# A two-block graph attention kernel: first head's rows spread by TensorE, Relu after the next exponential, and four norm buffers with two bank pairs for the turns

### What is the reference?

```python
def layer(x, src, dst, W1, a_src1, a_dst1, b1, heads, c, W2, a_src2, a_dst2, b2):
    h = gat(x, W1, a_src1, a_dst1, b1, heads, c, concat=True)
    return gat(elu(h), W2, a_src2, a_dst2, b2, 1, 768, concat=False)

def gat(x, W, a_src, a_dst, b, heads, c, concat):
    h = (x @ W).reshape(N, heads, c)
    al_s, al_d = (h * a_src).sum(-1), (h * a_dst).sum(-1)
    e = leaky_relu(al_s[src] + al_d[dst], 0.2)
    ex = exp(e - segment_max(e, dst)[dst])
    alpha = ex / (segment_sum(ex, dst)[dst] + 1e-16)
    out = segment_sum(alpha * h[src], dst)
    return (out.reshape(N, -1) if concat else out.mean(1)) + b

x = layernorm(x + layer(x, src, dst, ..., heads=8, c=96))      # first block
# the second block adds each node's edge to itself
x = layernorm(x + layer(x, src_and_self, dst_and_self, ..., heads=4, c=512))
```

### Which lines change?

For head 0 both kinds of rows are spread by TensorE and copied out, and the source rows of head 1 are loaded without waiting for head 0's maxima. ScalarE's Relu of the previous head's features is issued after the next step's exponential instead of before it. In the first block's second layer the norm has four buffers; turns use bank pair 2, 3 or 6, 7 by turns; output tiles 4 to 9 use bank pairs 0 and 4; turns and scores follow one output tile later and in twos; tile 8 is turned right after tile 9's products, its features for the second block come before tile 9's turn, and tiles 8 and 9 are the first whose features are made (`FIRST`), straight from SBUF.

```diff
-        ytile = ring[:, 0:2, 0:F]
+        ytile = ring[:, :, 0:F]
...
-            return g + 1 - (g >= G0) - (g >= G1) - (g >= G2)
+            return g - (g >= G0) - (g >= G1) - (g >= G2)
...
-            return n + 6 * (G0, G1, G2).index(g)
+            return n + 6 * (0, G0, G1, G2).index(g)
...
-            return 2 * (d % 4) if g == G2 or d < 4 else (0, 4, 6)[(d - 4) % 3]
+            if g == G2:
+                return 2 * (d % 4)
+            return (0, 6, 4, 2)[d] if d < 4 else (0, 4)[d % 2]
...
-        Y_BANK = 2
+        def turn_bank(n):
+
+            return 4 if n < T else (6, 2)[(n - T) % 2]
+
+        TURNS = {4: [0], 5: [1, 2], 6: [3, 4], 7: [5, 6], 8: [7]}
+        Y_SPLIT = {3: [0], 4: [1, 2], 6: [3, 4], 7: [5, 6], 8: [7]}
+        FIRST = [8, 9, 0, 1, 2, 3, 4, 5, 6, 7]
+
+        def stored_y(n):
+
+            return [16 * len(range(i, n % T, 4)) + 16 * (n // T) * len(range(i, T, 4)) for i in range(4)]
...
-                for t in range(T):
-                    n = k * T + t
-                    if k == 0 and t < 2:
+                for i in range(0 if k else 2, T):
+                    t = i if k else FIRST[i]
+                    n = k * T + i
+                    if n < 4:
                         pool.wait_ge(yt_stored[t], 16 * (T // 2))
-                        pool.wait_ge(al1_done, T - 1 + t)
-                    if n >= 2:
-                        pool.wait_ge(*(al1_done, T + n - 1) if n < T + 2 else (lin_done, D2 + n - 1))
...
-            load_as(0)
             load_as(1)
-            row_of_m(0)
...
-                sp.dma_start(x1[d * P:(d + 1) * P, :], ytile[0:P, d % 2, :]).then_inc(y_stored[d % 2], 16)
-                if d >= 2:
-                    store_turned(d - 2)
+                sp.dma_start(x1[d * P:(d + 1) * P, :], ytile[0:P, d % 4, :]).then_inc(y_stored[d % 4], 16)
+                for y in Y_SPLIT.get(d, ()):
+                    store_turned(y)
...
-                bank = 4 if n < T else Y_BANK
-                if n >= 1:
-                    pe.wait_ge(xt_lo, n)
+                bank = turn_bank(n)
+                if n < T:
+                    if n >= 1:
+                        pe.wait_ge(xt_lo, n)
+                elif n >= T + 2:
+                    pe.wait_ge(xt_lo, n - 1)
...
+            spread_row(al_src[0:P, 0, :], (0, 1, 2), PIECES)
             turn_scores(0, HA, 7)
-            turn_m(0)
+            pe.wait_ge(m_done, 1)
+            pe.wait_ge(spread_used, spreads(0, 3))
+            spread_row(pcol[0:P, 0, :], (3, 4, 5), PIECES)
+            spread_row(pcol[0:P, 1, :], (0, 1, 2), PIECES)
+            pe.wait_ge(spread_used_v, spreads(0, 6) // 2)
...
-                        if d == 4:
-                            pe.wait_ge(o_used, n0 + 2)
-                        for y in (0, 1, 2) if d == 4 else (d - 2,):
+                        for y in TURNS.get(d - 1, ()):
+                            pair_y(y)
+                        for y in TURNS.get(d, ()):
+                            if y < 2:
+                                pe.wait_ge(o_used, n0 + (2, 4)[y])
                             turn_y(y)
-                if g == G0:
-                    for d in range(T - 2, T):
-                        turn_y(d)
-                    pe.wait_ge(xt_lo, 2 * T)
-                    pair_scores(0, T - 1, PS[0:P, Y_BANK + 1, 300:304])
-
-            def turn_y(d):
-                turn_x(T + d, ytile[0:P, d % 2, :], lambda: pe.wait_ge(y_done, d + 1))
-                if d >= 1:
-                    pair_scores(0, d - 1, PS[0:P, Y_BANK + 1, 300:304])
+
+            def turn_y(y):
+                turn_x(T + y, ytile[0:P, y % 4, :], lambda: pe.wait_ge(y_done, y + 1))
+
+            def pair_y(y):
+                pe.wait_ge(xt_lo, T + y + 1)
+                pair_scores(0, y, PS[0:P, turn_bank(T + y) + 1, 300:304])
...
+                i = t if k else FIRST.index(t)
+                n = D2 + k * T + i
+                if i == 0:
                     pe.wait_ge(w1b_in, 16 * (k + 1))
-                    if k == 0:
-                        pe.wait_ge(xt_lo, 2 * T)
                     if k >= 2:
                         pe.wait_ge(zb_done, 3 * (HA + k - 1))
-                if t == 1 and k >= 2:
+                if i == 1 and k >= 2:
                     pe.wait_ge(mt_used, rows(G1 + k - 1))
-                if t == 1 and k == 0:
-                    pe.wait_ge(al1_used, T)
-                pe.wait_ge(xt_in[t % 2], 16 * ((k * T + t) // 2 + 1))
+                if k == 0 and i < 2:
+                    pe.wait_ge(xt_lo, T + t + 1)
+                    pe.wait_ge(al1_used, t)
+                else:
+                    pe.wait_ge(xt_in[t % 2], 16 * ((k * T + i) // 2))
...
-            for t in range(T):
+            turn_y(T - 2)
+            pair_y(T - 2)
+            for i, t in enumerate(FIRST):
                 head_features(0, t)
-                if t == 0:
+                if i == 0:
+                    turn_y(T - 1)
+                    pair_y(T - 1)
+                if i == 1:
                     pe.wait_ge(al1_used, T)
                     turn_scores(G1, 2, 2)
                     spread_row(al_src[0:P, G1, :], (3, 4, 5), PIECES)
-                if t >= 2:
-                    pe.wait_ge(al1_used, T + t - 1)
-                pair_scores(1, t, PS[0:P, t % 2, 0:4])
-                if t == 4:
+                if i >= 2:
+                    pe.wait_ge(al1_used, T + i - 1)
+                pair_scores(1, t, PS[0:P, i % 2, 0:4])
+                if i == 5:
                     pe.wait_ge(alt_used, 2)
-                    pe.wait_ge(al1_used, T + 5)
+                    pe.wait_ge(al1_used, T + 6)
                     pe.wait_ge(m_done, G1 + 1)
                     pe.wait_ge(spread_used, spreads(G1, 3))
                     spread_row(pcol[0:P, 0, :], (3, 4, 5), PIECES)
...
+            def first_scores(y):
+                scores_in(0, y, PS[0:P, turn_bank(T + y) + 1, 300:304])
+
             def x_high(n):
-                if n > T:
-                    scores_in(0, n - T - 1, PS[0:P, Y_BANK + 1, 300:304])
+                if T + 2 <= n < 2 * T - 1:
+                    first_scores(n - T - 2)
                 act.wait_ge(xt_ready, n + 1)
...
+            def elu_relu(n, width, g, at):
+
+                v, _ = elu_in(n, at)
                 act.wait_ge(exp_v_done, n + 1)
                 nc.scalar.activation(v[0:width], v[0:width], ACT.Relu, bias=b1[0:width, g:g + 1]).then_inc(e_done, 1)
...
+            row_out_of(0, 0, as_z[:, :], PIECES, (0, 1, 2))
             scores_out(HA, 0, 7)
-            m_out(0)
+            row_out_of(0, 3, p_b[:, 0, :], PIECES, (3, 4, 5))
...
                         elu_exp(g - 1, CA, g - 1, 2)
+                    if t == 9:
+                        elu_relu(g - 1, CA, g - 1, 2)
                     if t == 10:
                         elu_high(g - 1, CA, 2)
...
+                    if g == G0 and d == T - 1:
+                        x_high(2 * T - 2)
+                        first_scores(T - 3)
                     act.wait_ge(var_done, n0 + d + 1)
                     nc.scalar.activation(rstd[0:P, 0:1], aggr[0:P, 1:2], ACT.Sqrt, bias=eps_c[0:P, 0:1]).then_inc(std_done, 1)
-                    if g == G0 and d >= 2:
-                        x_high(T + d - 2)
-                if g == G0:
-                    for d in range(T - 2, T):
-                        x_high(T + d)
-                    scores_in(0, T - 1, PS[0:P, Y_BANK + 1, 300:304])
+                    if g == G0:
+                        for y in Y_SPLIT.get(d, ()):
+                            x_high(T + y)
             second_layer(G0, 1, D1)
+            first_scores(T - 2)
...
-                k, t = i // T, i % T
+                k, t = i // T, i % T if i >= T else FIRST[i]
                 head_high(k, t)
                 if i == 0:
+                    x_high(2 * T - 1)
+                    first_scores(T - 1)
+                if i == 1:
                     scores_out(2, 1, 2)
+                    act.wait_ge(y_stored[2], stored_y(T)[2])
                     row_out_of(G1, 0, as_b, PIECES, (3, 4, 5))
                 if k == 0:
-                    scores_in(1, t, PS[0:P, t % 2, 0:4])
+                    scores_in(1, t, PS[0:P, i % 2, 0:4])
...
-                    if g == G1:
+                    if g in (0, G1):
...
+            def second_row(g):
+
+                for i, (bank, (c, w)) in enumerate(zip((0, 1, 2), PIECES)):
+                    dve.wait_ge(spread_done, spread(g, 6 + i + 1))
+                    nc.vector.tensor_copy(p_b[0:P, 1, c:c + w], PS[0:P, bank, 0:w]).then_inc(spread_used_v, 1)
+
             maxima(0)
+            second_row(0)
...
-                    y = ytile[0:P, d % 2, :]
+                    y = ytile[0:P, d % 4, :]
...
-                    if d >= 2:
-                        dve.wait_ge(y_stored[d % 2], 16 * (n0 // 2 + d // 2))
+                    if d >= 4:
```

(129 more changed lines are left out.)

3 lines of the change are left out of this document (removed).

### Where does the old version spend its time?

One profiled execution on the slowest core, in us unless ns is written; L12 is line 12 of the kernel. 1 busy time (PEld: TensorE's weight loads), 2 busy tenths in 40 slices (PEclk: granted clock), 3 DMA queues, 4 the chain that ended last, 5 costly groups with the idle time before them and its releaser, 6 DMA issues.

```text
span 1778.8 us, 20916 instructions
## 1 busy us (share of the span) xinstructions
PE 1432.1 (81%) x7610; PEld 982.4 (55%) x7610; DVE 1232.7 (69%) x1806; ACT 567.8 (32%) x726; POOL 87.2 (5%) x156
## 2 busy tenths in 40 slices
PE   6899933645567568959889989899999698999797
PEld 3576721322333337847677645455555356887586
DVE  7788858999999974888536736675875932114874
ACT  3245412334344451123112523443534531000420
POOL 6000000000000000000000000000000001000000
PEclk9999976877787788969889999899999899999899
DMA  3245211111111033501433323555435345110032
GB/s 102 57 124 178 92 33 57 43 53 54 39 54 46 17 91 108 148 36 56 118 122 91 94 88 62 99 137 89 100 64 108 68 53 205 61 61 21 1 104 79
DMA packets 96661, 142.94 MB, mean 80 GB/s; under 512 B 53830, under 2 KB 71038, under 8 KB 93987
## 3 DMA queue, kind: packets, MB, share of 16 engines
q1 hardware_dynamic: 85714, 82.60, 18.7%
q0 software_dynamic: 10864, 59.19, 11.0%
HBM read 103.29 MB, written 38.47 MB: 80 GB/s over the span
## 4 chain that ended last, share of the span: by engine, by line
PE 49%; DVE 27%; issue 9%; DMA 8%; ACT 5%; DVEq 1%; POOL 1%; SPq 0%; ACTq 0%; POOLq 0%
PE PS L706 13%; PE PS L890 11%; DVE ring L1448 7%; PE PS L709 7%; PE PS L969 5%; DVE ring L1499 4%; DVE areg L1514 4%; PE PS L747 4%; DMA h1s<-hl_out 4%; DVE ring L1514 3%; PE PS L805 3%; PE PS L778 1%; DVE areg L1521 1%; ACT ring L1127 1%; PE PS L697 1%
## 5 line engine op out<-in xcount | busy, mean ns | idle before, releaser
L969 PE MATMUL PS<-areg,hreg 125*128 125x375 f16 (+1 forms) x1440 | 265.8, 342 | 9.2 <-DVE wbuf L1542 7.5
L805 PE MATMUL PS<-areg,hreg 125*128 125x375 f32 (+1 forms) x480 | 205.5, 577 | 53.8 <-DVE areg L1514 53.8
L1127 ACT ACTIVATE ring<-ring,al_low 125x1250 f32<-125x1250 f32 x140 | 187.0, 1336 | 169.2 <-DVE ring L1499 167.8
L890 PE MATMUL PS<-hreg,areg 125*125 125x385 f16 (+1 forms) x1200 | 209.4, 335 | 13.7 <-ACT areg L1135 13.0
L1499 DVE SCALAR_TENSOR_TENSOR ring<-p_b,al_rest 125x1250 f32<-125x1250 f32 x140 | 210.9, 1514 | 6.2 <-DMA p_b<-p_rows 3.8
L969 PEld LDWEIGHTS PS<-areg,hreg 125*128 125x128 f16 x1440 | 140.9, 98 | 126.0 <-DVE wbuf L1542 8.2
L890 PEld LDWEIGHTS PS<-hreg,areg 125*125 125x125 f16 x1200 | 165.7, 140 | 55.5 <-issue 13.3
L805 PEld LDWEIGHTS PS<-areg,hreg 125*128 125x128 f32 x480 | 96.3, 211 | 143.5 <-issue 84.5
L1595 DVE CUSTOM_DVE_ANT_0 wbuf<-PS,wbuf 125x768 bf16<-125x768 f32 x40 | 36.7, 955 | 137.6 <-ACT hreg L1231 118.6
L1514 DVE SCALAR_TENSOR_TENSOR areg<-ring,counts 125x1250 f32<-125x1250 f32 x80 | 116.4, 1455 | 11.9 <-ACT ring L1127 11.8
L1448 DVE CUSTOM_DVE_ANT_0 ring<-wbuf,nomask 125x1250 bf16<-125x1250 f32 x80 | 111.5, 1455 | 18.9 <-DMA wbuf<-as_rows 18.6
(11 more groups left out here) (207 smaller groups left out, 2028.1 us busy)
## 6 DMA issues: line engine op xcount, KB each, us to landing
xt<-x1t POOLq DMA_DIRECT2D x40, 375.0 KB, 3.3
p_b<-p_rows SPq DMA_DIRECT2D x11, 1220.7 KB
hreg<-in_L_gnn_W SPq DMA_DIRECT2D x48, 256.0 KB, 4.7
h1s<-hl_out SPq DMA_DIRECT2D x28, 312.5 KB, 7.0
ring<-h1s POOLq DMA_DIRECT2D x10, 875.0 KB, 4.8
stage<-in_L_gnn_W SPq DMA_DIRECT2D x32, 192.0 KB, 5.3
w2b_s<-arow SPq DMA_DIRECT2D x32, 192.0 KB, 6.3
wbuf<-as_rows SPq DMA_DIRECT2D x8, 610.4 KB
```

The source lines that it names most:

```text
L805: last = nc.tensor.matmul(PS[:, bank + q, 0:w], h0[0:P, t, g, :], a32[0:P, t, c:c + w], start=t == 0, stop=t == T - 1)
L890: last = nc.tensor.matmul(PS[0:P, b + i, 0:w], ahl[0:P, la, t, d * P:(d + 1) * P], hl2[0:P, lh, t, c:c + w], start=begin and la + lh == 0, ...
L969: last = nc.tensor.matmul(PS[:, bank + q, 0:w], lhs, ahl[0:P, l, t, c:c + w], start=t == 0 and i == 0, stop=t == T - 1 and i == len(terms) ...
L1127: nc.scalar.activation(ring[0:P, j % 2, :], ring[0:P, j % 2, :], ACT.Exp, bias=al_low[0:P, g % 2, t:t + 1]).then_inc(exp_done, 1)
```

### How long did it take before?

| what | value |
|---|---|
| time, median of 3 (range) | 1782.49 us (1780.34 to 1782.73) |
| profiled execution, its span | 1780.64 us, 1778.8 us |
| busy: PE, DVE, ACT | 81%, 69%, 32% |
| granted TensorE clock, whole span | 0.903 |
| 240 to 300 us, first head's maxima and weights | clock 0.50 |
| 845 to 870 us, first turns | PE busy 16.78 of 25 us, clock 0.66 |
| 870 to 915 us, output tiles | PE busy 45.00 of 45 us, clock 1.00 |
| 915 to 935 us, last turns | PE busy 12.15 of 20 us, clock 0.70 |
| scores of one tile for two heads (PE L697), full clock | 0.99 us |
| 950 to 1000 us, features of the second block | PE busy 49.05 of 50 us, clock 1.00 |

### What was expected?

Three stretches were each short of work for the engine that should carry it. Gains of 4.5 + 7 + 21 = 32.5 us gave 1750; with a little kept back, 1752 us, range 1742 to 1767.

### What happened to the run time?

The kernel now needs 1.3% less time.

The changed kernel took 1761.09 us (median of 4 runs, 1760.43 to 1763.3) beside 1782.61 us for the kernel before: a ratio of 0.9873, 95% interval 0.9856 to 0.9890. That is 21.5 us, inside the range, against a forecast gain of 30.5. The two profiled executions are 19.6 us apart, since that of the kernel before (1780.64 us) was 2 us faster than its median; the stretches of the two kernels are read from them.

A forecast was written before the change was run, and what follows sets the result against it.

The forecast's parts named there:

- 2 kept back: Held back from the 32.5 us summed gain for waits that reappear; forecast 1752 us instead of 1750.
- First head: First layer's first head: TensorE spreads replace DRAM waits; maxima start near 247.3, second head's near 271.5; gain 4.5 us.
- Eight heads: First layer's heads: next exponential goes ahead of ScalarE's Relu, about 1.1 us in each of seven heads; gain 7 us.
- Second layer: First block, 844.92 to 874.22: four buffers and two bank pairs let tiles follow each other; gain 12 to 13.8 us.
- Only banks 0 and 4 for the output tiles: Second layer, tiles 4 to 9: each waits some 6 us for VectorE, costing 36 us; 1787 us, chance of slower 0.03.
- Waits that reappear: Reserve for first norm scores, loads of tiles 0 and 1, and the head whose weights VectorE makes beside them.
- End of the layer: Second layer, 918.86 to 937.36: tile 8 turned at once, features over last norm, about 2 us waits; gain 8 to 10 us.
- The chain behind is TensorE's until 1055: After the second layer's changes: TensorE sets the chain until 1055, so the 21 us gained there are kept.

### Why was the prediction right on the whole, with its second layer far too large?

The change made the kernel 21.5 us faster (ratio 0.9873, 0.9856 to 0.9890), where 30.5 were forecast, in a range of 15.5 to 40.5. **The main cause is that work which waited for another engine, or for a trip through DRAM, was moved to where nobody waits**: by the traces, which are 19.6 us apart, 4.7 us in the first head, 7.3 us in the eight heads of the first layer, 6.3 us in the second layer and 1.3 us behind it. The forecast had 4.5, 7 and 21, less 2 kept back. Measured alone, the first head's spreads took 0.35%, the Relu 0.47% and the second layer 0.73% off the kernel before; together they measured 1.27%, which agrees within the intervals. The time came out inside the range since the range was wide enough for a second layer that brought a third of its forecast; that part is luck.

- *First head: two DRAM waits of 11.82 and 6.77 us become spreads by TensorE, gain 4.5 us.* Right: 4.7 us, and 4.7 us with this part alone. The first maxima started at 248.3 (forecast 247.3) and the second at 271.1 (271.5). The twenty spreads took 7.13 us and not 9, since the clock rose during them (0.68 on average from 264 to 271 us).
- *Eight heads: Relu behind the next exponential, 1.1 us in each of seven heads.* Right, though the profile of the kernel before shows VectorE's 11.8 us only as a wait for exponentials and does not name the Relu. Heads of the short kind went from 49.8 to 48.7 us, and with this part alone the kernel took 0.47% less (0.30 to 0.65%), while VectorE's wait fell from 11.8 to 2.0 us. What the forecast did not see is that heads come in two kinds, 2.8 us apart, by when TensorE's clock rises. Executions with the same instructions in these heads had two or three long ones before the Relu was moved and between none and three after it. Both of the two executions compared here had two; that the trace's 7.3 us lie so near the 7 forecast is in part owed to this.
- *Second layer: four buffers and two bank pairs let the tiles follow each other, 12 to 13.8 us.* This step failed, in size and in its premise that turns wait for VectorE only. The first stall did go, but by the end of the tenth output tile (tile 9) only 0.2 us of gain was left. The turn of a tile's last two slices writes the bank from which ScalarE must first copy four columns of scores. That copy stood in ScalarE's program behind the next norm's square root. TensorE waited 4.62, 0.97 and 0.98 us for a copy of 0.16 us, with ScalarE idle, and the tiles behind the first and the third of these pauses took 11.6 and 11.5 instead of 9.9 us (granted clock 0.86 against 1.00). With the copies moved ahead of the norms, and nothing else changed, the stretch from the first norm to the spread of the next source scores took 11.0 us less, tile 9 ended 75.0 us after the first norm instead of 87.7, and the ratio to the kernel before was 0.9808 (0.9792 to 0.9824). The forecast's 12 to 13.8 us are in that kernel: tile 9 ended 86.3 us after the first norm in the kernel before, and 86.3 + 1.6 (one more turn and pair of scores) - 75.0 = 12.9.
- The Trainium skill says in PSUM — Partial Sum Buffer, section Engine vs sequencer instructions, that the queues of ScalarE and VectorE are strictly first in, first out. The trace agrees: the copy's input was ready at about 857.4, ScalarE had nothing to do from 858.3, and the copy ran at 863.41, right behind the square root ahead of it.
- *Only banks 0 and 4 for the output tiles, each tile waiting some 6 us for VectorE: the way to a slower kernel, 1787 us.* It did not come. No output tile waited for its bank; with the score copies ahead of the norms the tiles ran at 9.9 us without a gap. (By the forecast's own terms the price gives 1750 + 36 = 1786 us.)
- *Waits that reappear.* One did that was not named: the store of the first turned tile, sent at 841.08 behind the stores of four normalized tiles, took 11.1 us to land and held ScalarE and VectorE for 6 us. With the stores of the first five normalized tiles cut to one row it landed in 2.8 us, and the stretch from the first norm to the next spread took 3.5 us less; with the score copies ahead of the norms too they made no difference (97.75 against 97.76 us). The shortest store of such a tile in the changed kernel took 2.4 us; the 8.3 us between 2.8 and 11.1 came from what ran beside it.
- For DMAs that GpSimd issues, the Trainium skill gives in DMA: Bandwidth & Descriptors, section Anatomy of one DMA — SWDGE (gpsimd) path, a fixed cost of about 2.0 us. The trace agrees so far that GpSimd's loads of turned tiles (375 KB) took 3.0 to 3.4 us from 990 to 1010 us in the changed kernel, above that cost.
- *End of the layer: tile 8's turn and features over the last norm, 8 to 10 us.* Too large as well. From the end of tile 9 to the next spread the kernel before took 27.2 us by the same count of work (23.90 + 4.93 - 1.64) and the changed one 21.1: 6.1 us. The two waits of 2 us were as forecast (1.98 and 1.99 us). What was missed is that the clock was low behind each of them (0.72 and 0.70), so that the features of tiles 8 and 9 took 5.6 us each instead of the 3.9 us that a tile takes at full clock. The kernel before had one such tile (5.3 us), the changed one two.
- *The chain behind is TensorE's until 1055, so it keeps the gain.* Right: 18.3 us at that spread are 19.6 at the last product group of the second block's first head and 19.6 at the end. The 1.3 us more are for the most part a wait of TensorE for a turned tile from DRAM (1.13 us at 1005.20 in the kernel before) that is no longer there.

### What carries over to other kernels?

When buffers and banks are doubled so that a fast engine need not wait, look next at the short instructions that hand a buffer back: each one's place in its engine's program is a dependency, and one of 0.16 us here, behind an unrelated wait, cost 11 of the 13 us that the buffers and banks were worth. For each wait of the engine that sets the pace, ask whether the releasing engine was busy or merely waiting for something else. Price a pause of TensorE as the pause plus the matmuls that may run at the lower clock behind it.

### What did the runs show of the hardware?

- Behind pauses of 1 to 5 us some output tiles were slower. In the kernel with short stores, a tile of 60 matmuls took 11.70 us behind waits of 0.98 and 0.18 us (granted clock 0.84), and another 9.89 us behind waits of 0.98 and 0.59 us (1.00): a pause may or may not cost 1.8 us of lower clock. Where the tiles followed each other without a pause, each took 9.9 us.
- In equal heads, each begun after 16 us of idling, the clock rose in the first 15 us (0.71 over the window) or did not (0.50), and such heads took 49.8 or 52.6 us. How many of six heads were long was 2 or 3 in kernels with the same instructions there, and 0 to 3 in those with the Relu moved, so that the six heads took between 289.1 and 296.2 us in the latter.
- A store of 375 KB, sent behind four others of that size, 5 us apart, and beside loads of 375 KB that took 6.2 to 9.4 us, needed 11.1 us to land; the DMA engines were busy for 42 to 58% of the time on average from 825 to 850 us. With those stores and the next one cut to one row it landed in 2.8 us.
